# Two ScalarE copies change places in each slot of a pipelined loop

### What is the reference?

```python
c  = _L0_cond_ref(x, ...)            # gelu(x_b^T W_sess[id] + b_sess[id]) @ W2 + b2, masked in time
x  = x + _L0_ffn_ref(c, ...)         # f = c(fp16) @ dequantized W (fp16) + bias; this sum is x1
h  = _L1_cond_ref(x, ...)            # x1 @ base_weight^T + base_bias + (x1 @ A[id]^T) @ B[id]^T
x  = x + _L1_ffn_ref(h, ...)         # h @ W^T + b, plus a low-rank delta with routing weights
```

### Which lines change?

In each slot of ScalarE's loop `x_hi` comes ahead of `f_copy`. The order on the other engines and the slots ahead of the loop stay.

```diff
                 if n < NT:
                     c_copy(n)
+                if n - 2 < NT:
+                    x_hi(n - 2)
                 if n - 1 < NT:
                     f_copy(n - 1)
-                if n - 2 < NT:
-                    x_hi(n - 2)
                 if n + 1 < NT:
                     gelu(n + 1)
```

### What does the profiler show before the change?

One profiled execution on the slowest core, in us unless ns is written; L12 is line 12 of the kernel. 1 busy time (PEld: TensorE's weight loads), 2 busy tenths in 40 slices (PEclk: granted clock), 3 DMA queues, 4 the chain that ended last, 5 costly groups with the idle time before them and its releaser, 6 DMA issues.

```text
span 177.4 us, 3951 instructions
## 1 busy us (share of the span) xinstructions
PE 169.4 (95%) x1269; PEld 117.7 (66%) x1269; DVE 129.9 (73%) x318; ACT 81.2 (46%) x181; POOL 70.3 (40%) x96
## 2 busy tenths in 40 slices
PE   6889999999999997999999999999999999999993
PEld 2757763666665764666675677666779868778881
DVE  4999989975586683687987878867564578866941
ACT  0481385736875543755676566756232401022000
POOL 7557923004335607566653861043042822420000
PEclk9999999999999999999999999999999999999999
DMA  3989950299659423778263366144213364663983
GB/s 103 291 270 240 250 192 7 83 292 292 239 134 349 167 82 79 230 213 248 67 181 83 81 195 180 47 83 154 57 30 127 88 191 153 194 217 115 380 339 115
DMA packets 25678, 30.34 MB, mean 171 GB/s; under 512 B 7467, under 2 KB 16811, under 8 KB 25659
## 3 DMA queue, kind: packets, MB, share of 16 engines
q1 hardware_dynamic: 21392, 18.81, 34.5%
q0 software_dynamic: 3648, 11.08, 20.5%
q10 hardware_dynamic: 618, 0.22, 0.5%
HBM read 19.34 MB, written 6.55 MB: 146 GB/s over the span
## 4 chain that ended last, share of the span: by engine, by line
PE 84%; DVE 6%; issue 3%; DMA 3%; POOL 2%; ACT 1%; DVEq 0%; POOLq 0%; ACTq 0%
PE ps_all L1240 24%; PE ps_all L1189 8%; PE ps_all L1071 7%; PE ps_all L1101 7%; PE ps_all L1154 6%; PE ps_all L1166 5%; PE ps_all L1214 4%; PE ps_all L1244 4%; PE ps_all L1193 4%; PE ps_all L1212 3%; DMA WT<-L_dram,idx_l 3%; PE ps_all L1380 2%; PE ps_all L1082 2%; DVE pid_f L639 1%; PE ps_all L1227 1%
## 5 line engine op out<-in xcount | busy, mean ns | idle before, releaser
L1240 PE MATMUL ps_all<-G,xT_all 128*128 128x512 f32 x192 | 52.4, 406 | 0.0
L1240 PEld LDWEIGHTS ps_all<-G,xT_all 128*128 128x128 f32 x192 | 34.1, 189 | 10.6 <-issue 4.7
L341 POOL DMA_INDIRECT wsel<-in_L_cond_W_sess,idx_w x16 | 16.8, 1052 | 44.7 <-PE ps_all L1154 40.4
L491 ACT ACTIVATE gel<-ps_all,bsess 128x256 f32<-128x256 f32 x64 | 25.2, 485 | 7.0 <-PE ps_all L1154 6.8
L620 DVE TENSOR_TENSOR xT_all<-ps_all,xT_all 128x512 fp32r<-128x512 f32 (+2 forms) x37 | 18.8, 509 | 11.4 <-ACT xT_all L423 10.4
L353 POOL DMA_INDIRECT lz<-L_z_dram,idx_l x16 | 16.0, 1002 | 23.5 <-PE ps_all L1227 22.0
L423 ACT ACTIVATE xT_all<-ps_all 128x512 fp32r<-128x512 f32 (+1 forms) x36 | 16.3, 456 | 14.3 <-PE ps_all L1227 8.6
L1189 PE MATMUL ps_all<-W,cT 128*128 128x512 f16 x64 | 21.2, 382 | 0.1
L362 POOL DMA_INDIRECT WT<-L_dram,idx_l x16 | 15.7, 984 | 13.7 <-PE ps_all L1244 10.1
L620 DVE TENSOR_TENSOR x_all<-x_all,ps_all 128x512 f32<-128x512 f32 (+1 forms) x24 | 14.8, 661 | 7.5 <-PE ps_all L1380 6.0
L1193 PE MATMUL ps_all<-ident,x_all 128*128 128x128 f32 x64 | 16.5, 273 | 0.1
(11 more groups left out here) (186 smaller groups left out, 278.9 us busy)
## 6 DMA issues: line engine op xcount, KB each, us to landing
out<-x_all SPq DMA_DIRECT2D x15, 256.0 KB, 2.4
x_all<-in_x SPq DMA_DIRECT2D x3, 1024.0 KB, 8.3
az<-AT SPq DMA_DIRECT2D x44, 64.0 KB, 2.3
Wbs<-AT SPq DMA_DIRECT2D x20, 64.0 KB
x_all<-in_L_ffn_W SPq DMA_DIRECT2D x2, 512.0 KB, 4.4
x_all<-in_L_cond_base_weight SPq DMA_DIRECT2D x4, 256.0 KB, 7.0
x_all<-in_L_cond_lora_B_w SPq DMA_DIRECT2D x4, 256.0 KB, 6.5
x_all<-in_x SPq DMA_DIRECT2D x2, 512.0 KB, 8.7
```

The lines of the kernel that those rows point to most:

```text
L341: nc.gpsimd.indirect_dma_start(wsel[:, u, :], None, W_sess.rearrange("s c h -> (s c) h"), bass.IndirectOffsetOnAxis(idx_w[:, t:t + 1], 0)) ...
L491: nc.scalar.activation(gel[:, j, :], ps[j][:, 0:TH], ACT.Gelu, bias=bsess[:, BT * t + j:BT * t + j + 1]).then_inc(s_gelu, 1)
L1240: mm(dst, xT_all[:, t, a * KC + j, :], G[:, c, j, :], start=i == 0, stop=False, skip_group_check=True)
```

### How fast was the old version?

| what | us |
|---|---|
| median of three runs (lowest, highest) | 178.32 (178.11, 178.69) |
| the profiled execution, its own time | 179.19 |
| its span | 177.4 |
| TensorE busy | 169.4 (95%) |
| VectorE busy | 129.9 (73%) |
| ScalarE busy | 81.2 (46%) |
| starts of the `hidden` products of four slots | 101.41, 107.13, 112.99, 118.71 |
| so, from slot to slot | 5.72, 5.86, 5.72 |
| longest piece of the chain of waits after 66 us, a DMA | 4.53, from 70.10 |

### What was predicted before the run?

The prediction took TensorE, busy 95% of the span, to bound the kernel. It added 0.48 us for the gelus in four slots and 0.37 for the last x1, +0.85 us in all: 179.1 us, range 178.6 to 179.6.

### Did it help?

Slower: a run takes 1.1% more time than it did.

| what | before, us | after, us |
|---|---|---|
| median of three runs (lowest, highest) | 178.32 (178.11, 178.69) | 180.54 (179.44, 181.31) |
| the profiled execution, its own time | 179.19 | 180.54 |
| its span | 177.4 | 178.8 |
| TensorE busy | 169.4 | 170.0 |

The kernel became slower: the ratio is 1.011, 95% interval 1.006 to 1.0159. Three runs that spread over 1.9 us size it poorly, and the two profiled spans differ by 1.4 us, not 2.2. Repeated beside the kernel before on one chip, the change gave a ratio of 1.0073 (interval 1.0032 to 1.0113), about 1.3 us of 178.3. All ratios and ranges leave out the executions that fell into a slower state at a lower granted clock.

The account below looks back on a forecast made before the run.

Parts of the forecast that it names:

- In all other slots: On VectorE, f and the next x1 come 0.6 us later, but x1 is wanted over a microsecond later, so no loss.
- The last sum of x1 comes 0.37 later: At the loop's end TensorE waits for the last x1; f's copy starts about 0.48 us later, some 0.1 comes back: 0.37.
- The gelus come 0.12 later: ScalarE's gelus start 0.12 us later; TensorE's transpose of h waits for two in four odd-tile slots: 0.48 us.
- The sum: Whole kernel: both waits together add 0.85 us, with no slack behind to swallow it; slower 74%.
- The way to no slowdown: The first copy's release comes hardly later, only the end-of-loop wait stays: 178.6 us, within 0.3% (22% chance).

### Why was the prediction wrong?

The main cause of the loss is that x1 of tiles 14 and 15 is summed later. The sum needs f, and on ScalarE f's copy had moved behind the copy of the transposed x1, so that it starts about 0.5 us later. At the end of the loop TensorE waits for both sums: once ahead of its product for f of tile 15, whose call also transposes the x1 of tile 14 (3.27 us of that stretch instead of 2.84), and once ahead of the last transposes of x1 (5.76 instead of 5.42), together 0.77 us. With the two copies exchanged in these two slots alone the kernel took 0.53% more (interval 0.17 to 0.88), about 0.9 us; the whole change took 0.73% (0.32 to 1.13) in the same comparison. With the exchange kept and the bias of these two tiles left out on VectorE, the two stretches fell to 2.64 and 4.99.

Point by point:

- **In all other slots, the prediction said, x1 comes 0.6 us later for nothing, because it is wanted over a microsecond later.** This is the step that failed: it put the wait for x1 of tile 14 at nothing. The claim holds in the middle of the loop, where the sum ended at 109.54 and TensorE's next call that reads x1 started at 111.58. It does not hold behind the loop. There VectorE's sum for tile 14 ended at 127.08 and TensorE's load for the call that needs it started at 127.31, with 0.46 of idleness noted as "issue"; there was no slack. The sum came 1.04 later against the start of the profile. Of that, 0.61 had come in before (0.54 in the loop, 0.07 ahead of it), and the other 0.43 went through in full. With the bias of the last two tiles left out, this stretch fell to 2.64: even before the change it held 0.20 of this wait.
- **The last sum of x1 comes 0.37 later, and TensorE waits for it.** Right: 0.34 in the profile after, 0.33 in the repeated one and in the kernel with only the two late slots changed. The reason given also held: f's copy started 0.48 later, counted from TensorE's product for tile 15, and 0.11 of it came back between the bias and the sum.
- **The gelus come 0.12 later, and four slots with an odd tile pass it on: 0.48.** The mechanism is right, the size was a little too large. The delay was 0.10. TensorE's weight load of the transpose of h came 2.03 or 2.04 after `hidden` in all four slots of all four traces that have the exchange there, and 1.92 or 1.93 in all four slots of the three that don't. That makes 0.40. Against the one trace of the kernel before only 0.30 shows, since in its last slot the transpose's weight load and the next start 0.21 apart where 0.12 or 0.13 is usual; two other traces without the exchange in this slot lack this gap, and there the slot takes 5.66 instead of 5.76. What makes the gap, no row shows. The whole change measured 0.33 more in the loop in its repeated trace. With the exchange in only those slots whose gelus belong to odd tiles the loop took 0.52 more, of which 0.30 is this; with it only in the others, 0.05 less. So the rule of odd and even tiles holds.
- **The sum.** 0.48 + 0.37 = 0.85 was forecast. The traces give 0.30 + 0.43 + 0.34, about 1.1, and 1.33 where one further slot is 0.22 longer. The measured median lies another 0.9 above that, and the repeated comparison (1.3 us) shows that this part was scatter of three executions. So of the 1.44 us between the forecast of 179.1 and the measured 180.54, about 0.9 is chance. Without it the forecast would have been too low by 0.2 to 0.5: the 0.43 that it left out, less the 0.21 by which its two terms exceed 0.30 and 0.34, and with or without the 0.22 of the one slot.
- **The way to no slowdown**, that the first copy's release would hardly move, did not come: it moved by 0.10.

What stays open is a slot of 5.94 instead of 5.72 us in the middle of the loop (101.70 to 107.64 in the profile after). ScalarE stands idle 0.23 ahead of that slot's gelus, with the `hidden` product noted as the releaser, and TensorE's transpose of h follows 2.01 after `hidden` instead of 1.68. It stands in the same slot in three of the four traces in which the slots of odd tiles' gelus are changed, in the repeated whole change not, and in none of the three traces without that exchange. Whether the exchange brings it about or it is chance, four against three traces don't settle. Open too is the scatter ahead of the loop: its first event stands anywhere from 73.59 to 74.74 in the seven traces.

### What carries over to other kernels?

Where an engine's order changes in every turn of a loop, judge the first and last turns by themselves: TensorE had less other work there to hide a late result (4.05 us from the start of one such call to the next, 123.26 to 127.31, where a slot of the loop takes 5.72), and two turns of eleven made most of this loss. In a software pipeline follow a moved result to the call that reads it for any tile, not only to the product that bears its number; here the call for tile 15 also transposed tile 14. An idle time marked "issue" can be a wait whose releaser the profile doesn't name, as the 0.46 here was, so compare it with the end of every operation that the code makes the instruction wait for.

### What did the runs show of the hardware?

- TensorE's busy time, as the profile models it, can hide a wait. Ahead of the product for tile 15 it reads 2.80 busy of 2.84 us in the kernel before; with the bias left out the same 13 instructions took 2.64.
- Two copies of 128 x 512 from PSUM on ScalarE, 0.60 and 0.59 us long, start 0.50 apart (107.74 and 108.24). The Trainium skill, page "ScalarE: Activation LUTs", section "What ACT_TABLE_LOAD costs", puts such an instruction without a pointer operand at 186 ns + 0.833 ns an element and the overlap of neighbours at about 93 ns. An estimate from that page is 0.61 us each and 0.52 apart, and the trace agrees within 0.02 us.
- The scatter of one kernel goes in part with the mean granted clock. Of the 28 executions of the kernel before that one comparison counts, 16 took 177.57 to 178.39 us, all at a clock of 0.999 or 1.00; of eleven between 179.09 and 179.48, eight had 0.99 and three 0.998 or 1.00. A difference of 0.3% needs many executions, or stretches of the traces cut at the same events.
